# GpSimd's clears behind the normalised rows, and given-back semaphores cleared inside three stages' blocks

## What was changed

The function `clear_semaphores` and its three blocks are removed. The numbers of the given-back semaphores are collected where a stage list ends, and GpSimd clears them inside the blocks of ca, ma and la, behind the second `n_rstd` and ahead of the stage's own memsets. In ga, gf and ca GpSimd also waits until VectorE has written all four normalised tiles (`z_ready` at `SEQ * NT`) before it begins its memsets. The stages lt and rf, and ma's and la's memsets, get no such wait.

```diff
--- before.py
+++ after.py
@@ -142,6 +142,19 @@
             act.wait_ge(self.turned, b + 1)
             act.activation(self.zT[:, b * TOK:(b + 1) * TOK], self.psum[self.banks[b]][:, 0:TOK], ACT.Copy)\
                .then_inc(self.zt_ready, 1)
+
+
+def given_back(nc):
+
+    return sorted(int(s) for s in nc.released_uncleared_semaphores)
+
+
+def clear_given_back(pool, numbers):
+
+    first = [s for s in numbers if s - 1 not in numbers]
+    last = [s for s in numbers if s + 1 not in numbers]
+    for a, b in zip(first, last):
+        pool.sem_clear(range(a, b + 1))
 
 
 def choose_tables(act, ident, idle, func):
@@ -1273,6 +1286,7 @@
             def _(pool):
 
                 norm.gpsimd(pool)
+                pool.wait_ge(norm.z_ready, SEQ * NT)
                 pool.memset(v[:], 0.0).then_inc(init, 1)
                 pool.memset(ones[:], 1.0).then_inc(init, 1)
                 pool.wait_ge(init, 2)
@@ -1620,7 +1635,7 @@
                 rounds(dve, up, down)
 
 
-def chunk_attention(nc, name, x, z, zT, weights, ident, psum, start, before):
+def chunk_attention(nc, name, x, z, zT, weights, ident, psum, start, before, old):
 
 
 
@@ -1722,6 +1737,8 @@
             def _(pool):
 
                 norm.gpsimd(pool)
+                clear_given_back(pool, old)
+                pool.wait_ge(norm.z_ready, SEQ * NT)
                 pool.memset(vbd[:], 0.0).then_inc(init, 1)
                 pool.wait_ge(init, 1)
                 for e in range(2):
@@ -1959,7 +1976,7 @@
                         to_stream(closed)
 
 
-def latent_attention(nc, name, x, z, zT, weights, ident, identb, psum, before):
+def latent_attention(nc, name, x, z, zT, weights, ident, identb, psum, before, old):
 
 
 
@@ -2104,7 +2122,7 @@
                 dve.wait_ge(x_done, SEQ)
 
 
-def memory_attention(nc, name, x, z, zT, weights, ident, psum, start, before):
+def memory_attention(nc, name, x, z, zT, weights, ident, psum, start, before, old):
 
 
 
@@ -2786,18 +2805,6 @@
         sp.dma_start(held[n][:], ap).then_inc(w_ld, 16)
 
 
-def clear_semaphores(nc):
-
-    given_back = sorted(int(s) for s in nc.released_uncleared_semaphores)
-    first = [s for s in given_back if s - 1 not in given_back]
-    last = [s for s in given_back if s + 1 not in given_back]
-    with nc.Block() as block:
-        @block.gpsimd
-        def _(pool):
-            for a, b in zip(first, last):
-                pool.sem_clear(range(a, b + 1))
-
-
 def build_program(nc, dram, out):
 
     scratch = nc.dram_tensor("group_scratch_dram", (SEQ, TOK * CH), F32, kind="Internal").ap()
@@ -2841,9 +2848,7 @@
                 zT = sb("z0T", [P, SEQ * TOK], ctx=own)
                 grouped_attention(nc, "ga", x, zT, ga, scratch, ident, psum, lo, "n0")
             local_stack(nc, lo, x, z, consts, psum, "n1")
-        clear_semaphores(nc)
-
-
+        first = given_back(nc)
         later = {n: held_weights(nc, whole, n, wts(n)) for n in ("ca", "gf", "ma", "la", "rf")}
         with ExitStack() as early:
             lt = LocalBuffers(nc, early, "lt", 64, 8, 2, wts("lt"))
@@ -2864,16 +2869,18 @@
 
             with ExitStack() as own:
                 zT = sb("z2T", [P, SEQ * TOK], ctx=own)
-                chunk_attention(nc, "ca", x, z, zT, later["ca"], ident, psum, load_middle, "n2")
+                chunk_attention(nc, "ca", x, z, zT, later["ca"], ident, psum, load_middle, "n2",
+                                first)
                 gated_feed(nc, "gf", x, zT, later["gf"], ident, psum, lt, "n3")
-                memory_attention(nc, "ma", x, z, zT, later["ma"], ident, psum, load_end, "n4")
-            clear_semaphores(nc)
+                second = [s for s in given_back(nc) if s not in first]
+                memory_attention(nc, "ma", x, z, zT, later["ma"], ident, psum, load_end, "n4",
+                                 second)
             local_stack(nc, lt, x, z, consts, psum, "n5")
-        clear_semaphores(nc)
 
         with ExitStack() as own:
             zT = sb("z6T", [P, SEQ * TOK], ctx=own)
-            latent_attention(nc, "la", x, z, zT, later["la"], ident, identb, psum, "n6")
+            latent_attention(nc, "la", x, z, zT, later["la"], ident, identb, psum, "n6",
+                             first)
             routed_feed(nc, "rf", x, zT, later["rf"], ident, psum, out, "n7")
     return nc
```

## The program it belongs to

```python
def _layernorm(x, axis=-1, eps=1e-05):
    m = jnp.mean(x, axis=axis, keepdims=True)
    v = jnp.var(x, axis=axis, keepdims=True)
    return (x - m) / jnp.sqrt(v + eps)
...
    x = x + _L0_attn_ref(_layernorm(x, axis=-1), ...)   # attention, 16 heads of 8            (ga)
    x = x + _L0_ffn_ref(_layernorm(x, axis=-1), ...)    # 6 layers of local attention + FFN   (lo)
    x = x + _L1_attn_ref(_layernorm(x, axis=-1), ...)   # attention in chunks of 64           (ca)
    x = x + _L1_ffn_ref(_layernorm(x, axis=-1), ...)    # gated feed, integer weights, 384    (gf)
    x = x + _L2_attn_ref(_layernorm(x, axis=-1), ...)   # reads of two decaying memories      (ma)
    x = x + _L2_ffn_ref(_layernorm(x, axis=-1), ...)    # 2 layers of local attention + FFN   (lt)
    x = x + _L3_attn_ref(_layernorm(x, axis=-1), ...)   # latent causal attention             (la)
    x = x + _L3_ffn_ref(_layernorm(x, axis=-1), ...)    # feed routed to one of 8 experts     (rf)
```

## Where the time went without the edit

| | before |
|---|---|
| median of 3 runs | 1014.84 us (1013.97 to 1015.98) |
| time of the profiled execution | 1021.63 us |
| its span on the slowest core (core 6) | 1019.8 us |
| spans of the 8 cores | 999.4 to 1019.8 us |
| granted TensorE clock of the 8 cores | 0.928 to 0.964 |
| TensorE (PE) busy | 871.8 us, 85% |
| VectorE (DVE) busy | 659.3 us, 65% |
| ScalarE (ACT) busy | 530.4 us, 52% |
| GpSimd (POOL) busy | 503.4 us, 49% |

### One profiled run, no edit

The page is one execution under the profiler, slowest core; times in us unless marked ns, Lnnn a source line. Parts: engine busy times, 40 slices in busy tenths (PEclk is TensorE's granted clock), DMA queues, the critical chain, the costliest instruction groups (busy, mean ns, idle before and its releaser), DMA issues. The chain is left out here.

```text
span 1019.8 us, 24909 instructions; the slowest of 8 cores (999.4 to 1019.8 us)
## 1 busy us (share of the span) xinstructions
PE 871.8 (85%) x7471; PEld 602.2 (59%) x7471; DVE 659.3 (65%) x1606; ACT 530.4 (52%) x1041; POOL 503.4 (49%) x499
## 2 busy tenths in 40 slices
PE   4998579999999899998899986686769889878898
PEld 3776345666666666666566665454655556656576
DVE  4776377877888778787687872664546665633333
ACT  0244266876777768777587772331324565533221
POOL 6000397787787877877678770203125632601000
PEclk9999699999999999999999999897868787878899
DMA  8100032135225325225312230610502110100000
GB/s 264 44 8 11 5 79 43 38 79 144 44 43 144 80 43 145 58 43 125 84 38 59 42 61 2 192 59 0 184 1 37 26 33 17 29 10 1 1 1 11
DMA packets 139203, 59.30 MB, mean 58 GB/s; under 512 B 122913, under 2 KB 135714, under 8 KB 137922
## 3 DMA queue, kind: packets, MB, share of 16 engines
q1 hardware_dynamic: 139074, 57.71, 23.6%
HBM read 29.90 MB, written 0.52 MB: 30 GB/s over the span
## 5 line engine op out<-in xcount | busy, mean ns | idle before, releaser
L462 POOL TENSOR_TENSOR lo_t<-lo_qc,lo_table 128x256 f32<-128x256 f32 x192 | 149.5, 804 | 60.9 <-ACT lo_qc L784 52.0
L445 POOL TENSOR_TENSOR lo_rn<-lo_ssq,lo_power 128x8 f32<-128x8 f32 x96 | 170.3, 1778 | 17.1 <-DVE lo_ssq L545 16.6
L950 PE MATMUL bank<-lo_wqkv,lo_hT 128*128 128x512 f32 x288 | 144.0, 603 | 6.2 <-ACT lo_sq L792 3.8
L558 DVE TENSOR_TENSOR lo_t<-lo_qc,lo_table 128x512 f32<-128x512 f32 x96 | 76.0, 792 | 12.4 <-ACT lo_qc L784 9.4
L118 POOL MEMSET n_power<- 128x2 f32 x8 | 0.8, 101 | 166.8 <-POOLq L1253 86.3
L967 PE MATMUL bank<-ident_sb,lo_qr 128*128 128x128 f32 x384 | 61.0, 282 | 16.7 <-DVE lo_hu L663 10.7
L579 DVE TENSOR_TENSOR lo_qr<-lo_t,lo_rn 128x512 f32<-128x512 f32 x96 | 65.2, 688 | 14.3 <-POOL lo_t L474 13.1
L967 PEld LDWEIGHTS bank<-ident_sb,lo_qr 128*128 128x128 f32 x384 | 42.0, 142 | 53.6 <-issue 53.6
L474 POOL TENSOR_TENSOR lo_t<-lo_t 128x512 f32<-128x512 f32 x48 | 61.1, 1273 | 17.3 <-DVE lo_t L558 17.0
L65 PE MATMUL bank<-ident_sb 128*128 128x128 f32 x334 | 55.0, 335 | 15.7 <-PEq L2794 9.0
L536 DVE TENSOR_REDUCE lo_ssq<-lo_sq 128x8 f32<-128x512 f32 x96 | 64.1, 678 | 4.9 <-ACT lo_sq L792 4.8
(11 more groups left out here) (345 smaller groups left out, 1970.4 us busy)
## 6 DMA issues: line engine op xcount, KB each, us to landing
lo_vw<-lo_vtok SPq DMA_DIRECT2D x180, 128.0 KB, 3.4
lo_wqkv<-in_lo_Wqkv_dram SPq DMA_DIRECT2D x6, 1536.0 KB, 9.2
rf_W<-in_rf_W_dram SPq DMA_DIRECT2D x2, 2048.0 KB, 13.2
lt_vw<-lt_vtok SPq DMA_DIRECT2D x28, 128.0 KB, 3.0
lo_wo<-in_lo_Wo_dram SPq DMA_DIRECT2D x6, 512.0 KB, 9.6
lo_w<-in_lo_W_dram SPq DMA_DIRECT2D x6, 341.0 KB, 6.5
lt_wqkv<-in_lt_Wqkv_dram SPq DMA_DIRECT2D x2, 768.0 KB, 7.8
lo_w<-in_lo_W_dram SPq DMA_DIRECT2D x6, 192.0 KB, 5.9
```

What stands on the lines that cost most here:

```text
L445: pool.tensor_tensor(out=rn[:, n % 4, :], in0=ssq[:, n % 4, :], in1=power[:], op=ALU.pow)\
L462: last = pool.tensor_tensor(out=dst[:, :, o:o + 32], in0=src[:, :, s:s + 32], in1=table[:, i // SEQ % 2, u // 2, row, o:o + 32].unsqueeze( ...
L558: dve.tensor_tensor(out=fresh(t1[:, n % TB, :], HD), in0=fresh(qc[:, n % 4, :], HD), in1=table[:, i // SEQ % 2, t, row, :].unsqueeze(1).to ...
L950: pe.matmul(psum[bank][:], hT[:, i % 2, t * P:(t + 1) * P], wqkv[:, i // SEQ % 2, col:col + CW], start=True, stop=True).then_inc(qkv_ready ...
```

## Measured

Run time went down by 0.94%.

The changed kernel takes 1004.81 us (median of 22 runs; before 1015.5 us in the 22 runs beside them). The ratio to the kernel before is 0.9906, with a 95% interval of 0.9889 to 0.9922. Of 1015.5 us that is 9.5 us less, and the interval spans 7.9 to 11.3 us.

A forecast was written before the change was run, and what follows sets the result against it. The prediction took the short VectorE, GpSimd and transpose chain opening each stage as the bound. Terms 4.3 + 1.2 + 0.45 + 1.5 + 3.2 - 0.4 = 10.2 us less gave 1004.6 us, range 1001.5 to 1008.5 us.

The forecast's parts named there:

- The clears: Gated feed, first attention, chunk attention: GpSimd's clears moved behind VectorE's last two normalising writes save 4.3, 1.2 and 0.45 us.
- The clock in the gated feed: TensorE runs the gated feed at clock 0.79 behind the hole; without it about 2 us return, 1.5 counted.
- The semaphore blocks: VectorE waits 4.2 us in all at three semaphore blocks, 0.32 us at a plain boundary; removing them saves 3.2 us.
- The delay in the memory attention: Semaphore clearing in the memory attention delays the memsets that TensorE waits for; 0.4 us taken off the saving.
- Time taken out of these stretches should come off the end: Stage openings: every core sits on a short chain and nothing else fills these stretches, so time saved there shortens the kernel.
- the way to the other side: Stages shift against TensorE's throttle; long local stages get less clock: 1.4% longer busy time adds 12 us, ending near 1017.
- The sum: Whole kernel: savings from clears, clock and blocks, less the memory attention's delay, total 10.2 us.

## Looking back

### Why the prediction was right, and where it was not

**Result and main cause.** 1004.6 us was forecast and 1004.81 us measured; 10.2 us less was forecast, 9.5 us measured (ratio 0.9906, 0.9889 to 0.9922). The main cause is the wait in the gated feed, whose stage is 5.7 us shorter: GpSimd's memsets for the second local stack no longer shut out VectorE's last two normalising writes, which fell from 4.93 to 0.60 us on every core, and TensorE's clock no longer falls in the idle time that they left. With the rest of the change in place and only this wait taken out, the kernel stood at 0.9989 (0.9957 to 1.0020), practically where it was before. By these ratios the wait is worth 0.8% of the time within the change. Part of that is clock: compared at an equal granted clock (an estimate from the spans and mean clocks of all runs, by which 0.01 of clock costs 6.8 us), the whole change gave 8.4 us, and 4.2 us with this wait taken out.

**The clears, forecast 4.3 + 1.2 + 0.45 us: right.** Moving GpSimd's clears behind the normalising writes was to free VectorE. All three pairs of writes take 0.60 us after, from 4.93 us in the gated feed, 1.80 us in the first attention and 1.05 us in the chunk attention. The later clears delayed nobody; in the gated feed they ended at 692.7 us and the stage at 700.0 us.

**The clock in the gated feed, forecast 1.5 us: right in size and cause.** On the slowest core the granted clock of the feed's matmuls rose from 0.79 to 1.00, on two of the eight cores it stayed low at first, and the stage fell by 5.7 us on the mean, 1.4 us more than the hole of 4.3 us. The kernel before with 16 matmuls that nobody reads put into the hole, and the writes still held for 4.93 us, had a stage 2.2 us shorter. So the clock fell because TensorE stood idle there.

**The semaphore blocks, forecast 3.2 us: right.** VectorE's wait at the three places fell from 4.2 us to 1.1 us. Alone, the moved clears made the kernel 0.5% faster (0.2 to 0.7%), and 3.3 us faster at an equal clock.

**The delay in the memory attention, forecast 0.4 us: this step failed.** The clear there takes 0.29 us on GpSimd's sequencer, at the same moment as GpSimd's second power, and the stage's memsets start as close behind the power as before. The cost was 0.

**"Time taken out of these stretches should come off the end": this holds for the whole change and fails for its parts.** The gated feed's wait alone took 5.2 us out of its stage, and by the ratio the kernel was 0.5% slower (0.1 to 0.9%; the medians over all runs are 0.2% apart). Over all its runs 39% of the cores stood at a mean clock under 0.94, against 16% before, and in the execution that was traced the second local stack or the last stage ran at a granted clock of 0.81 on all eight: the second local stack took 174.6 us on a core with that clock and 159.2 us on one without it. That is the way to the other side which the prediction had named. The cores that it did not reach took 1001.4 us against 1004.8 us, so on them the time did come off the end. The whole change, with 15% of the cores under 0.94, was not turned round. With that wait kept and the stage padded back to near its old length the share was 12%, and with that wait and the moved semaphore clears together it was 6% and the kernel 0.5% faster. Where the later stages stand in time may decide how many cores are slowed; with 12 runs of a kernel, on two chips, that is supported and not shown. What lowers the clock of a core stays open.

**The sum.** Its terms were sound, but that the total came so near, 10.2 against 9.5 us, is partly luck. It needed a mean clock in the later stages like that of the kernel before (0.958 after, 0.957 and 0.959 before), and a shift of 0.006 is worth 4 us. The ratios of the parts do not add for that reason: the two small waits alone gave 0.5%, the moved clears alone 0.5%, both together 0.1% (0.4% faster to 0.2% slower), with a mean clock of 0.953 in place of 0.959. At an equal clock the parts do add: 3.2 us for the gated feed's wait, 1.6 us for the two small ones and 3.3 us for the moved clears are 8.1 us, against 8.4 us for the whole.

### What to carry to other kernels

Look for a short VectorE instruction that suddenly takes as long as a row of GpSimd memsets beside it: here a pair of 0.60 us took 4.93 us, and one wait that puts the memsets behind it gave it all back, with the idle TensorE's lost clock on top. Clear semaphores inside a block in which GpSimd is waiting anyway, not in a block of its own. And on eight cores, judge a change of some 5 us by the stage's duration and by spans compared at an equal clock, beside the end time: the ratio of end times had the wrong sign for one part here, while the cores that kept their clock were 3.4 us faster. Look also at which runs a ratio leaves out, when the clock decides that.

### What the runs showed of the hardware

- VectorE's writes can be held across several GpSimd memsets that follow each other without a gap: two writes of 128x128, 0.60 us together elsewhere, stood for 4.93 us over memsets of 0.53, 2.66 and 1.83 us.
- VectorE instructions that read PSUM were not held. In the kernel after, core 4, they ran while GpSimd cleared `lo_kbd` and `lo_vw`, ten one behind another in 4.93 us:

```profile
13.45 4.37 POOL L234 MEMSET lo_kbd<- 128x5120 f32 x1
...
15.56 4.93 DVE L1420 TENSOR_SCALAR ga_qT<-bank,ga_bq 128x256 f32<-128x256 f32 x10 [0.23 <-PE bank L1309]
17.75 7.04 POOL L236 MEMSET lo_vw<- 128x8320 f32 x1
```

- The granted clock has a value between the 1.2 and the 2.4 GHz level, 0.81, and it comes to pairs of cores: in the kernel with the gated feed's wait alone cores 0 and 1, 4 and 5, 6 and 7 ran most or much of the second local stack at it, cores 2 and 3 none of that stack, but most of the last stage. The Trainium skill, page "TensorE: Matmul & The Clock Gate", section "Part 1: The HAM clock gate (the "warmup" mystery)", has a current limit that takes a whole die to 13/16 of the clock. The value agrees with the 0.81 measured. That a die is taken as a whole does not: core 0 had 0.79 and core 2 of the same die 1.00 in the same 100 us of their spans, and in the kernel before core 6 had 0.79 from 765 to 865 us where cores 4 and 5 had 1.00. The traces do not say how far apart the cores started, so this rests on the spans of the cores lying side by side; as far as they do, the measurement decides.
- Clearing a range of semaphores takes GpSimd's sequencer 0.29 or 0.55 us and overlaps an instruction that GpSimd is executing.
